# Attention and normalisation in one block, with the reciprocal roots taken by GpSimd as a power and a Newton step

**Trace summary.** The page is one execution under the profiler, slowest core; times in us unless marked ns, Lnnn a source line. Parts: engine busy times, 40 slices in busy tenths (PEclk is TensorE's granted clock), DMA queues, the critical chain, the costliest instruction groups (busy, mean ns, idle before and its releaser), DMA issues. The chain is left out here.

```text
span 553.5 us, 12282 instructions
## 1 busy us (share of the span) xinstructions
PE 501.4 (91%) x4595; PEld 348.2 (63%) x4595; DVE 427.3 (77%) x984; ACT 356.8 (64%) x681; POOL 192.1 (35%) x248
## 2 busy tenths in 40 slices
PE   8999879799999999999997989999999566998797
PEld 3676335377888888788886677777777453333242
DVE  4889978688857575766654798898998487699887
ACT  0635525366465665646463668898988891999594
POOL 3000000469930000100000657877766274556400
PEclk9999999899999999999999999999999987999989
DMA  6940000022222232323220000000000000000024
GB/s 212 362 165 1 1 1 1 0 78 79 89 84 90 83 88 75 97 71 98 87 62 0 2 3 2 3 4 5 2 4 3 1 1 0 2 0 0 1 104 200
DMA packets 16554, 29.93 MB, mean 54 GB/s; under 512 B 4696, under 2 KB 4984, under 8 KB 16240
## 3 DMA queue, kind: packets, MB, share of 16 engines
q1 hardware_dynamic: 13312, 25.56, 14.2%
q10 hardware_dynamic: 3056, 3.56, 1.9%
q0 software_dynamic: 128, 0.03, 0.0%
HBM read 24.84 MB, written 4.31 MB: 53 GB/s over the span
## 5 line engine op out<-in xcount | busy, mean ns | idle before, releaser
L830 ACT ACTIVATE moe_high<-moe_act_h 128x512 fp32r<-128x512 f32 x64 | 40.4, 631 | 63.1 <-DVE moe_act_h L911 62.0
L1368 POOL TENSOR_TENSOR att_probs<-att_probs,att_inv 128x512 f32<-128x512 f32 x63 | 66.8, 1089 | 37.1 <-DVE att_inv L1284 37.0
L894 DVE TENSOR_TENSOR moe_low<-moe_act_h,moe_high 128x512 fp32r<-128x512 f32 x64 | 46.5, 726 | 25.6 <-ACT moe_high L830 24.4
L996 POOL COPY mask_pad<-gate_high 128x32 f32<-128x32 f32 x16 | 5.0, 341 | 171.5 <-POOLq L504 97.6
L911 DVE TENSOR_TENSOR moe_act_h<-moe_act_h,big 128x512 f32<-128x512 f32 x56 | 40.5, 723 | 17.8 <-ACT moe_act_h L841 17.8
L742 PE MATMUL main_bank<-moe_high,w_high 128*128 128x512 f32 x128 | 51.5, 402 | 1.7 <-DVE moe_low L894 1.7
L841 ACT ACTIVATE moe_act_h<-main_bank,b 128x512 f32<-128x512 f32 x64 | 43.6, 681 | 13.5 <-PE main_bank L713 13.2
L742 PE MATMUL main_bank<-moe_low,w_high 128*128 128x512 f32 x128 | 50.7, 396 | 0.0
L742 PE MATMUL main_bank<-moe_high,w_low 128*128 128x512 f32 x128 | 50.4, 394 | 0.0
L1273 DVE TENSOR_REDUCE att_neg_max<-main_bank 128x8 bf16<-128x512 f32 x64 | 40.9, 683 | 11.0 <-PE main_bank L1145 11.0
L1734 PE MATMUL ffi_bank<-ffi_xq,ints_t 128*128 128x512 bf16 (+1 forms) x192 | 46.0, 386 | 3.6 <-DVE big L1759 3.3
(11 more groups left out here) (279 smaller groups left out, 1300.8 us busy)
## 6 DMA issues: line engine op xcount, KB each, us to landing
big<-gate_dram SPq DMA_DIRECT2D x56, 256.0 KB, 3.1
x_all<-in_x SPq DMA_DIRECT2D x8, 512.0 KB, 9.8
out<-ffo_y SPq DMA_DIRECT2D x8, 512.0 KB, 2.6
big<-in_w ACTq DMA_DIRECT2D x1, 1024.0 KB, 7.9
big<-in_w SPq DMA_DIRECT2D x1, 1024.0 KB, 19.6
big<-in_down ACTq DMA_DIRECT2D x1, 704.0 KB, 15.8
big<-in_gate ACTq DMA_DIRECT2D x1, 640.0 KB, 10.0
big<-in_up ACTq DMA_DIRECT2D x1, 640.0 KB, 12.3
```

The costliest lines, as they stand in the source:

```text
L830: nc.scalar.activation(high[:, n % 2, :], act_h[:, n % 2, :], ACT.Copy).then_inc(high_ready, 1)
L894: nc.vector.tensor_tensor(low[:, n % 2, :], act_h[:, n % 2, :], high[:, n % 2, :].bitcast(F32), ALU.subtract).then_inc(low_ready, 1)
L1368: nc.gpsimd.tensor_tensor(part, part, bcast_last(inv[:, g, :], SEQ), ALU.mult).then_inc(norm_ready, 1)
```

**Timings so far.**

| what | us |
|---|---|
| median of three runs | 557.97 |
| lowest, highest | 555.61, 563.11 |
| the profiled execution: time | 555.57 |
| the profiled execution: span | 553.5 |
| busy: PE, DVE, ACT, POOL | 501.4, 427.3, 356.8, 192.1 |

**Task.**

```python
# x: 64 batches x 64 tokens x 256 features, float32
x = x + mixture_of_experts(low_rank_projection(x))
q, k, v = heads(x @ Wq.T), heads(x @ Wk.T), heads(x @ Wv.T)   # 16 heads of 16
attn = softmax(where(mask, -inf, q @ k.T * 0.25))
out = (attn @ v) @ Wo.T
rms = sqrt(mean(out * out, axis=-1) + 1e-6)
xn = out / rms * rms_scale
xn = xn * (1 + sc[batch]) + shift[batch]
# the feed-forward quantises xn with one scale for the whole tensor:
scale = sigmoid(clip) * max(abs(xn)) / 127
xq = clip(round(xn / scale), -128, 127) * scale
h = fake_quant(silu(xq @ Wgate.T) * (xq @ Wup.T))
x = x + h @ Wdown.T
```

**Modification.** The normalisation block is gone; its work is in the attention block, on semaphores of that block. Its four transposing banks are the score banks of attention, its top banks the turning banks. The drain after quad 15 is written out by hand for each engine, with the first normalisation chunks woven between the last turns, values and projections. The reciprocal root is taken on GpSimd alone: a power of -0.5 followed by one Newton step, for the first 24 tiles before the last two normalises of attention, for the last 8 after four chunks of shifts. Chunk 1 is scaled by VectorE and chunk 3 by GpSimd instead of ScalarE. The last group's normalise goes from VectorE to GpSimd. ScalarE no longer loads the table for the square root. The buffers for scaled and gained chunks lie over the split q, k, v weights and the split last chunk of x. In quad 2 the first half of quad 0's projection stands behind the shifts of groups 2 and 3.

```diff
+        SCALED_V, SCALED_G = 1, 3
+        SCALED_A = (0, 2, 4, 5, 6, 7)
+        def free_scaled(engine, c):
+            if c < 2:
+                engine.wait_ge(qkv_done, 6)
+            else:
+                engine.wait_ge(norm_turned, (c - 1) * KT)
...
-                    if unit(u, g) == GROUPS * QUADS:
-                        pe.wait_ge(last_norm, 1)
-                    else:
-                        pe.wait_ge(norm_ready, unit(u, g))
...
-                    if live(u - 2):
+                    if live(u - 2) and u > 2:
                         project(u - 2, 0)
                     if live(u):
                         shift(u, 2)
                         shift(u, 3)
                     if u == 1:
                         last_v(0)
+                    if u == 2:
+                        project(0, 0)
                     if live(u - 2):
                         project(u - 2, 1)
                     if live(u - 1):
                         values(u - 1)
...
+                def norm_turn(c):
+                    if c == SCALED_V:
+                        pe.wait_ge(scaled_v, 1)
+                    elif c == SCALED_G:
+                        pe.wait_ge(scaled_g, 1)
+                    else:
+                        pe.wait_ge(scaled_a, SCALED_A.index(c) + 1)
+                    if c == 0:
+                        pe.wait_ge(exp_ready, GROUPS * QUADS)
+                    for f in range(KT):
+                        need(pe, gained_ready, (c - 2) * KT + f + 1)
+                        for t in range(TILES):
+                            last = nc.tensor.transpose(norm_bank[2 * (c % 2) + f][:, block(t)], scaled[c % 2][:, t, block(f)],
+                                                       w["ident"][:, :])
+                        last.then_inc(norm_turned, 1)
                 occupy(nc, w, bank[7], 4)
                 every_quad(step)
+                turn(last_quad, 0)
+                turn(last_quad, 1)
+                norm_turn(0)
+                norm_turn(1)
+                turn(last_quad, 2)
+                turn(last_quad, 3)
+                for p in range(2):
+                    project(last_quad - 1, p)
+                values(last_quad)
+                norm_turn(2)
+                for p in range(2):
+                    project(last_quad, p)
+                for c in range(3, CHUNKS):
+                    norm_turn(c)
+                pe.wait_ge(turned_copied, GROUPS * QUADS)
+                occupy(nc, w, all_bank, 12)
+                pe.wait_ge(top_ready, 1)
+                nc.tensor.transpose(top_bank[0:1, 0:P], top[:, :], w["ident"][:, :]).then_inc(top_turned, 1)
+                pe.wait_ge(ones_set, 2)
+                nc.tensor.matmul(all_bank[:, 0:1], ones[:, :], w["no_key"][:, :], start=True, stop=False)
+                pe.wait_ge(row_ready, 1)
+                nc.tensor.matmul(all_bank[:, 0:1], ones[0:1, :], top_row[:, :], start=False, stop=True).then_inc(all_ready, 1)
...
-                def last_normalise():
-                    v.wait_ge(inv_ready, GROUPS * QUADS)
-                    part = probs[:, GROUPS - 1, :].rearrange("p (h n) -> p h n", n=SEQ)
-                    nc.vector.tensor_tensor(part, part, bcast_last(inv[:, GROUPS - 1, :], SEQ), ALU.mult).then_inc(last_norm, 1)
...
+                scale(SCALED_V)
+                heads_rest(last_quad - 1)
+                gain(0)
+                gain(1)
+                largest(0)
+                gain(2)
+                largest(1)
+                heads_rest(last_quad)
+                gain(3)
+                largest(2)
+                gain(4)
+                largest(3)
+                for c in range(5, CHUNKS):
+                    gain(c)
+                    largest(c - 1)
+                largest(CHUNKS - 1)
+                v.wait_ge(part_ready, CHUNKS)
+                nc.vector.tensor_reduce(top[:, :], part_max[:, :], AX_X, ALU.max).then_inc(top_ready, 1)
+                v.wait_ge(top_turned, 1)
+                nc.vector.tensor_reduce(top_row[:, :], top_bank[0:1, 0:P], AX_X, ALU.max).then_inc(row_ready, 1)
+                v.wait_ge(all_ready, 1)
+                quant_scale(nc, me, w, all_bank[:, 0:1], 0)
...
+                nc.gpsimd.memset(w["power"][:, :], -0.5).then_inc(ones_set, 1)
+                nc.gpsimd.memset(ones[:, :], 1.0).then_inc(ones_set, 1)
                 every_quad(step)
+                pool.wait_ge(ones_set, 2)
+                pool.wait_ge(squared, RMS_SPLIT)
+                rms_inverse(nc.gpsimd, mine, w, 0)
+                nc.gpsimd.sem_inc(inv_rms, 1)
+                normalise(last_quad, 2)
+                normalise(last_quad, 3)
+                shift(0)
+                shift(1)
+                scale(SCALED_G)
+                shift(2)
+                shift(3)
+                pool.wait_ge(squared, PAIRS)
+                rms_inverse(nc.gpsimd, mine, w, 1)
+                nc.gpsimd.sem_inc(inv_rms, 1)
+                for c in range(4, CHUNKS):
+                    shift(c)
...
-                    if u == QUADS + 1:
-                        rms_roots(nc, w, act, 0, rms_ready, root_ready)
-                    if live(u - 3):
+                    if live(u - 3) and u < last_quad:
                         square(u - 3)
...
-                    if u == QUADS:
-                        nc.scalar.activation(w["loaded"][:, :], w["clips"][:, 0:1], ACT.Sqrt)
...
+                heads(last_quad - 1)
+                scale(0)
+                turned_copy(last_quad, 0)
+                turned_copy(last_quad, 1)
+                keep(last_quad - 2)
+                turned_copy(last_quad, 2)
+                turned_copy(last_quad, 3)
+                scale(2)
+                keep(last_quad - 1)
+                heads(last_quad)
+                square(last_quad - 3)
+                square(last_quad - 2)
+                scale(4)
+                keep(last_quad)
+                square(last_quad - 1)
+                square(last_quad)
+                for c in range(5, CHUNKS):
+                    scale(c)
+                nc.scalar.activation(w["loaded"][:, :], w["clips"][:, 0:1], ACT.Silu)
...
+def rms_inverse(on, me, w, which):
     at = rms_part(which)
...
+    ms, step, inv = w["ms"][:, at], w["root"][:, at], w["rms_inv"][:, at]
+    me.link(on.tensor_scalar(ms, w["sq_sum"][:, at], 1.0 / D, EPS_RMS, ALU.mult, ALU.add))
+    me.link(on.tensor_tensor(inv, ms, w["power"][:, at], ALU.pow))
+    me.link(on.tensor_tensor(step, inv, inv, ALU.mult))
+    me.link(on.tensor_tensor(step, step, ms, ALU.mult))
+    me.link(on.tensor_scalar(step, step, -0.5, 1.5, ALU.mult, ALU.add))
+    me.link(on.tensor_tensor(inv, inv, step, ALU.mult))
+    me.link(on.tensor_scalar(inv, inv, w["no_key"][:, 0:1], None, ALU.add))
...
+        size = 4 * KT * CH
+        split["norm_scaled"] = nc.alloc_sbuf_tensor_at("norm_scaled", [P, 2, TILES, D], F32, offset=big_end)
+        split["norm_gained"] = nc.alloc_sbuf_tensor_at("norm_gained", [P, 2, KT, CH], F32, offset=big_end + 3 * size)
...
             attention(nc, w)
             shared.close()
-            normalise(nc, w)
```

More of the change, by code:

```diff
@@ L1060, in attention @@
         LAST = CHUNKS - 1
-        last_norm, added, high_ready, low_ready = (s.sem(n) for n in ("last_norm", "added", "high_ready", "low_ready"))
+        added, high_ready, low_ready = (s.sem(n) for n in ("added", "high_ready", "low_ready"))
         qkv_done, qk_taken, v_taken = (s.sem(n) for n in ("qkv_done", "qk_taken", "v_taken"))
@@ L1075, in attention @@
                  "exp_ready", "sum_ready", "inv_ready", "norm_ready", "turned", "turned_copied", "val_ready",
-                 "heads_copied", "heads_split", "wo_copied", "wo_split", "out_ready", "kept", "squared", "rms", "rms_ready", "root_ready")
+                 "heads_copied", "heads_split", "wo_copied", "wo_split", "out_ready", "kept", "squared", "rms")
         (half_ready, v_cleared, k_ready, v_ready_v, v_ready_a, score_ready, max_ready, shift_ready,
          exp_ready, sum_ready, inv_ready, norm_ready, turned, turned_copied, val_ready,
-         heads_copied, heads_split, wo_copied, wo_split, out_ready, kept, squared, rms, rms_ready, root_ready) = (s.sem(n) for n in names)
+         heads_copied, heads_split, wo_copied, wo_split, out_ready, kept, squared, rms) = (s.sem(n) for n in names)
         big = w["big"]
@@ L1087, in attention @@
         v_pairs = big[:, 2 * KT * TOK:3 * KT * TOK].rearrange("p (t b h d) -> p t b h d", t=PAIRS, b=2, d=DH)
+        last_quad = QUADS - 1
+        norm_bank, top_bank, all_bank = score_bank, turn_bank[0], turn_bank[1]
+        ones = s.sb("ones", [P, P])
+        top_row = s.sb("top_row", [1, 1])
+        part_max = s.sb("part_max", [P, CHUNKS])
+        top = s.sb("top", [P, 1])
+        scaled = [w["norm_scaled"][:, i, :, :] for i in range(2)]
+        gained = [w["norm_gained"][:, i, :, :] for i in range(2)]
+        tokens = big[:, 0:KT * TOK].rearrange("p (t n) -> p t n", t=PAIRS)
```

(115 more changed lines are left out.)

1 line of the change is left out of this document (removed).

**After the run.** The kernel now needs 0.6% more time.

| | before | after |
|---|---|---|
| median of 20 runs | 557.91 us | 561.5 us |
| lowest, highest | 555.36, 564.15 | 556.99, 568.46 |
| profiled execution: time, span | 555.57, 553.5 | 558.81, 556.7 |
| ratio to before, with its 95% interval | | 1.006 [1.0038, 1.0081] |

The account below looks back on a forecast made before the run. It took the drain's chain through all engines, then VectorE's pace, as limits before, and GpSimd's list as binding after the change. The sum 558.0 - 3.3 - 0.6 gave about 554 us, 8 in 10 between 548.5 and 559.

Parts of the forecast that it names:

- Which list binds: End of attention woven with normalisation: GpSimd's serial list binds, 24 us from about 431.0, so 455 at the earliest.
- The size of the power: GpSimd's two inverses: about 2 us each, seven small linked steps of at least a memset's 0.20 us, the power allowed more.
- the sum: GpSimd's 24 us list, 1.2 for the last reduce and three waits: top reduce near 462 instead of 465.1 us.
- the strongest way to the other side: Both powers on GpSimd's binding list cost, say, 5 us each, shifting all behind by 9: about 563 us; no separate chance.
- Its other case, GpSimd without a pause: Merged end of attention: the waits overlap and GpSimd runs solid, giving 550 us; no separate chance.
- The waits: On top of GpSimd's list: about 2.5 us for the first turned chunk, 2.5 for chunk 3, 1 for the late squares.
- What the interleaving is worth: Normalising while the last two quads are in flight: top reduce 3 to 3.5 us earlier.
- Quad 2: Projection waits 1.83 us for VectorE's copies, two shifts stuck behind; moving it frees the exponentials, only about 0.6 us off.

**Why the prediction was wrong.**

The prediction said 554 us, within 548.5 to 559; measured were 561.5 us, outside the range and on the other side of the time before.

Two measures are used below. The top reduce is VectorE's last one over the largest values of all chunks, for which the feed-forward waits; the stretch runs from VectorE's first reciprocal of the last quad's sums to that reduce. It was 36.41 us before the change and 41.63 after.

**Which list binds.** It said that the normalisation, once interleaved with the end of attention, would be bound by GpSimd's serial queue of normalises, inverses and shifts. In the main it was: from 428.13 us to the last shift GpSimd is busy but for 7.5 us of waiting for gains and small gaps. In these 7.5 us other engines' chains set the time.

**The size of the power.** This is the step that failed. Each inverse was put at about 2 us, seven small steps on the measure of a 0.20 us memset, 4 us for both. The power alone took 4.21 us for 24 columns and 1.68 us for 8, the whole inverses 6.3 and 3.5 us with their hand-overs: 5.8 us more than the sum held. The sum put the top reduce near 462 us and it started at 469.5; these 5.8 us are most of the 7.5 between. No row of the trace had a power in it; the memset says nothing of an operation that works on each element for long. The prediction named this as the strongest way to the other side, with 563 us at 5 us per power, but left it out of its range. The measured 561.5 is near that 563 partly by luck, as the two powers came to 5.9 us and not to 10, and 1.5 us of waits came on top. Its other case, GpSimd without a pause, works out at 548.5 us by its own list, and not at the 550 that it gives.

**The main cause of the measured outcome** is that power, 4.21 and 1.68 us long, at its place in GpSimd's queue. With the power replaced by a product, at the same place, the stretch fell from 41.63 to 35.50 us (before the change: 36.41), and the ratio to before from 1.006 [1.0038, 1.0081] to 0.9972 [0.9907, 1.0037], each against runs of the kernel before in its own session. With the power kept but the first inverse moved ahead of the last quad's first normalise, where GpSimd waited 3.84 us, the stretch fell to 34.43 us (part of that by the clock, granted 1.00 instead of 0.76 between the first shift and chunk 3's). With the new roots alone in the two old blocks, where GpSimd is idle anyhow, both powers cost nothing: 35.75 us. So the operation is long everywhere and dear only there. While it ran, it held back two normalises, both first scalings and TensorE.

**The waits.** The prediction counted 6 us: 2.5 for the first turned chunk, 2.5 for chunk 3 behind the last quad's projection, 1 for the late squares. Measured were 1.69 us for the first, 1.16 more for chunk 2 that it had not counted, 4.36 us for chunk 3, and nearly nothing for the squares: 7.5 with a last 0.25. The one for chunk 3 has a cause that it did not see: VectorE takes the low part of the last heads only behind the gain of chunk 2 and the reduce of chunk 1 (449.18 us, heads copied by 446.9), TensorE's projection waits for it, and the most part of it and the first turns behind it run at a clock of 0.57 (mean, 450 to 454 us). With that line moved ahead the stretch fell by 3.3 us; with fillers that keep the clock up it fell by 1.95. These overlap with one another (moving that line also raised the clock granted there from 0.76 to 0.89) and perhaps with the power's 6.1, so they are not to be summed. The order of that queue is a second cause of the loss. No run combines it with the early inverse.

**What the interleaving is worth.** The prediction gave it 3 to 3.5 us. With the product for the power the stretch was 0.9 us shorter than before, with the old roots in the merged block it was 2.3 us longer, as the second root then held VectorE for 2.5 us. The early start is real (the first shift comes 4.7 us earlier than before even with the power, 8.7 without), but the last quad's chain then lies in the middle of the normalisation: chunk 3's shift follows the first after 13.44 us, where it took 6.35 in a block of its own. The gain was given back there.

**Quad 2.** It forecast 0.6 us for moving the first half of a projection behind two shifts early in attention. The last quad's first reciprocal came 0.83 us earlier; 0.14 of it lay already at the entry into attention, so 0.7 is left. The way from that entry to the reciprocal was 123.55 us before the change and 123.73 with the new roots alone in the old blocks; with the projection moved it was 122.86 after the change and 122.32 with the old roots in the merged block. So the forecast holds, by four traces at full clock that differ in other things too; it was not tried alone.

**Not foreseen:** 1.0 us came back between the top reduce and the start of the feed-forward, where TensorE was granted 0.72 of its clock before the change and all of it, 2.4 GHz, after it.

What stays open: the kernels with the early inverse and with the new roots alone have ratios of 0.984 and 0.985, better by 5 us or more than their traces explain. Much of that is a different mix of granted clocks: nine of the 16 runs of the kernel before in that session had a mean clock of 0.961 to 0.966 and took 562.0 to 564.6 us, while neither of these kernels has a run below 0.968 among its four. At a mean clock of 0.981 the early inverse took 552.2 us (one run), the new roots alone 553.3 to 556.1 (three) and the kernel before 555.4 (one). What decides a run's clock no run here shows.

**What to carry to other kernels.**

An operation that no row of the trace shows has no price yet, and on a serial queue that is about to become the critical one its price goes in whole; widen the range by the named rival, or place the operation where that queue idles. When two stages are woven together, follow the chain of the old stage's last tile through every queue it now shares: one gain and one reduce ahead of its last link cost 3.3 us here. And a root moved from one full queue to another full one (GpSimd to VectorE) buys about half of what taking it away does.

**What the runs showed of the hardware.**

GpSimd's power took 4.21 us on 128x24 and 1.68 us on 128x8 float32 in all five profiled kernels that have it, so about 0.16 us a column and 0.4 us besides, an estimate from the two sizes; a product of the same shapes took 0.23 and 0.20.

VectorE's scaling of 128x256 out of and into SBUF took 0.35 us each with GpSimd idle, and up to 1.13 us while GpSimd normalised. The first of these rows is from the merged kernel with the old roots, the second from the kernel after the change; both give minimum, median and maximum in ns:

```profile
L1406 DVE TENSOR_SCALAR norm_scaled<-big,rms_inv x4: 347/348/353, 432.5 to 433.2; 128x256 f32<-128x256 f32 x4
```

```profile
L1405 DVE TENSOR_SCALAR norm_scaled<-big,rms_inv x4: 341/742/1133, 436.6 to 439.0; 128x256 f32<-128x256 f32 x4
```

The Trainium skill, in GPSIMD Engine Reference, section Specifications, says that GpSimd's way to SBUF is shared with VectorE and that instructions of VectorE in a two-port mode contend; the two rows agree with it, 0.35 us alone and up to 1.13 us beside GpSimd, though no run shows which mode the scalings ran in. The four scalings of chunk 1 took 2.71 us in the kernel after the change.

TensorE's clock followed its waits. In the kernel after the change the engine did next to nothing from 430.9 to 438.4 us. It was granted half, 1.2 GHz, from 434 us on and still had half through its next work; the columns are start:end, length, busy time of TensorE, its weight loads, VectorE, ScalarE and GpSimd with instruction counts, granted clock, DMA share and GB/s:

```profile
434.00:438.00 4.00, 0.00 (x0) 0.00 (x0) 1.40 (x3) 1.40 (x4) 3.38 (x8) 0.50 0.00 0
438.00:442.00 4.00, 3.65 (x17) 3.65 (x18) 3.80 (x6) 1.75 (x4) 2.31 (x3) 0.50 0.00 0
```

The Trainium skill, in TensorE: Matmul & The Clock Gate, section What's actually happening, says that the throttled state is the default and activity lifts it; the windows agree, with 0.50 behind the wait and 1.00 again from 446 to 450 us, after TensorE had worked all through 442 to 446. The clock decides more than the change does: in the profiled execution with the early inverse it fell to half at the entry into attention, and the last quad's first reciprocal came 128.3 us after GpSimd's clearing memset at that entry (305.06 to 433.39), instead of 122.9 in the kernel after the change (305.00 to 427.86).

```profile
304.00:308.00 4.00, 3.59 (x40) 2.10 (x40) 2.58 (x4) 2.07 (x4) 3.58 (x6) 0.59 0.01 4
308.00:312.00 4.00, 4.00 (x43) 2.64 (x40) 2.25 (x4) 0.00 (x0) 0.42 (x1) 0.50 0.00 0
```
